# Four buffers in turn for the last weight chunks, a quarter's stores in pairs, and an earlier read of the slot table, in a fused convolution and expert kernel

## The chip, the cores and the metric

The kernel runs on one core of one Trainium2 chip. The metric is device time in microseconds (us) of one execution. The engines are named as in the profile: PE is TensorE (PEld its weight loads), DVE is VectorE, ACT is ScalarE, POOL is GpSimd and SP is SyncE, which computes nothing here and issues most of the DMAs.

## The reference

The input x has 2 sequences of 4096 rows of 512 values. With xn = layernorm(x):

```
s   = causal convolution of xn along the sequence, one kernel of 4096 taps per channel
      k[d,l] = sum_n p*beta*gamma*scale * q^l,  p = sigmoid(delta), q = 1 - p*sigmoid(alpha)
      plus xn * omega
g   = silu(expert layer of xn): gate logits xn @ Wg.T + bg, the best 2 of 8 experts,
      softmax over the two, out = sum of the two (xn @ We[e].T + be[e]) * weight
out = x + s * g
```

All values are float32. We is 8 matrices of 512 x 512.

## The kernel before

Rows are taken in 64 tiles of 128. The program has four stages.

**Stage 1** (to about 94 us) loads x into the tile XN, normalises it and computes the gate logits on PE.

**Stage 2** (about 94 to 317 us) is the convolution. The 512 channels are 64 groups g of 8; 16 groups are a quarter q. For each group PE multiplies with the group's Toeplitz tile (`within`, L1244; the tile is loaded by a DMA that ACT issues four groups ahead at L227, 256 KB, and completed at L621), computes states (`states`, L1229), and adds the part from earlier tiles (`before`, L1254), for which DVE has first to run a scan and a product (`carry`, L793 and L798). DVE copies the next group's input (`x_copy`, L808) where POOL and ACT do not. ACT writes the group's result s over XN (`s_back`, L626, semaphore `o_ev`).

Into this stage other work is woven, in an order written out by hand:

- *Chunks for the maxima.* To scale the expert weights to fp16 the kernel needs their greatest absolute value. The weights are read once in 32 chunks of 256 KB. SP issues chunk n at L313, DVE reduces it at L769 (`maxima`, semaphore `w_free`). Even chunks go to buffer 0 (in rhs2), odd ones to buffer 1 (in RT) up to n = 9 and to buffer 2 (R, groups 8 to 11) after that. SP issues chunk n once DVE has read chunk n - 2. DVE's list in `then(...)` says behind which group's carry each maximum stands: chunk 18 in group 21, 19 and 20 in group 22, 21 to 23 in 23, 24 to 26 in 24, 27 and 28 in 25, and 29 to 31 with `weight_max` in 26. DVE works in order, so a maximum that waits for its chunk holds up the carry of the next group.
- *Routing.* DVE computes the slot of every row; POOL writes the slot table to DRAM with 64 indirect DMAs (L443, semaphores `sc_done`).
- *Stores of s.* SP stores each quarter of s to DRAM in 8 pieces of 512 KB (`store_s`, L325, semaphores `s_out[q]`). Quarter 0's pieces alternate with chunks 18 to 25.
- *Expert weights in fp16.* From group 32 on (`W0 = 8` times 4), SP loads the weights again in 16 half experts h of 512 KB into two halves of `stage` (`half_expert`, L331), each once DVE has finished with half expert h - 2 (`lo_ready`). ACT makes the high part (L646) and DVE the low part (L847), one column block for each group, so two groups for each half expert. The results overwrite XN's quarters 0 and 1: so ACT waits for `s_out[0]` ahead of group 32 and for `s_out[1]` ahead of group 48. Quarter 1 is stored in one piece behind each of the half experts 2 to 9, quarter 2 in two pieces behind each of 10 to 13. Then SP reads the slot table into TB (L350, `s_tab`) and the biases into BE (L352, 2 MB), both behind half expert 15.

**Stage 3** (about 317 us to the end) is the expert layer: 80 tiles of 128 table slots, each of one pair of experts, in rounds of four. POOL gathers x and s by the slot table (L484, L490) and scatters the results (L502); before it can begin it waits for `s_out[2]`, the last `rg_ready` and `s_tab`, and before the first gather of s for all of `s_out`. PE transposes and multiplies (L1310, L1319, L1323), ACT and DVE do the rest.

SP issues its DMAs in program order, and a wait on SP holds up everything behind it.

Of the kernel before, what the change touches and what calls it, by code (L numbers as in the profile page):

```python
# [14 lines left out]
P = 128  # L15
D = 512
NB = 2
NT = 64
TPB = NT // NB
NS = 16  # L20
GC = P // NS
# [27 lines left out]
TAKEN = 10  # L49
# [8 lines left out]
def program(nc, x, delta, alpha, beta, gamma, omega, weT, be, wgT, bg, cst, tok, out):  # L58
    f32, i32, bf16, f16 = mybir.dt.float32, mybir.dt.int32, mybir.dt.bfloat16, mybir.dt.float16
    ALU, ACT, AX = mybir.AluOpType, mybir.ActivationFunctionType, mybir.AxisListType  # L60
    with ExitStack() as ctx:
# [3 lines left out]
        def sem(name):  # L65
            return ctx.enter_context(nc.semaphore(name))
# [10 lines left out]
        R = sb("R", [P, NG, P])  # L77
# [58 lines left out]
        def lanes(memory, *counts):  # L136
# [12 lines left out]
               R[:, GC:GC + 4].rearrange("p g j -> p (g j)").rearrange("p (u h) -> p u h", u=2)]  # L149
# [22 lines left out]
        w_in, w_free = [sem(f"w_in{u}") for u in range(2)], sem("w_free")  # L172
# [48 lines left out]
        def chunk_at(n):  # L221

            return 0 if n % 2 == 0 else 1 if n < TAKEN else 2

# [9 lines left out]
        def need(eng, semaphore, value):  # L234

            if not isinstance(value, int) or value > 0:
                eng.wait_ge(semaphore, value)
# [25 lines left out]
        def _(sp):  # L263
# [44 lines left out]
            def chunk(n):  # L308

                need(sp, w_free, n - 1)  # L310
                if n == TAKEN + 1:
                    sp.wait_ge(rg_ready, GC + 4)
                sp.dma_start(wch[chunk_at(n)], we_rows[:, n:n + 1, :].rearrange("p o (u h) -> p (o u) h", u=2)  # L313
                             ).then_inc(w_in[n % 2], 16)
# [26 lines left out]
            for h in range(2 * NE):  # L341
                half_expert(h // 2, h % 2)
                if 2 <= h < 10:
                    store_s(1, h - 2)
                elif 10 <= h < 14:
                    store_s(2, h * 2 - 20)
                    store_s(2, h * 2 - 19)
            for done in sc_done:
                sp.wait_ge(done, 8 * NT)
            sp.dma_start(TB, table.rearrange("(p i) f -> p i f", p=P)).then_inc(s_tab, 16)  # L350
# [382 lines left out]
        def _(v):  # L733
# [32 lines left out]
            def maxima(*chunks):  # L766
                for n in chunks:
                    v.wait_ge(w_in[n % 2], n // 2 * 16 + 16)
                    V_.tensor_reduce(wmax[:, n:n + 1], wch[chunk_at(n)], AX.XY, ALU.max,  # L769
                                     apply_absolute_value=True).then_inc(w_free, 1)  # L770
# [300 lines left out]
            then((tile_experts,), (maxima, 24, 25, 26))  # L1071
            then((maxima, 27, 28))
# [324 lines left out]
```

## Time and profile before

| what | us |
|---|---|
| median of 3 runs | 803.97 |
| lowest and highest of these | 802.89, 808.88 |
| the profiled execution's own time | 804.76 |
| its span, first to last instruction | 802.9 |
| PE busy in the span | 693.3 |
| DVE busy | 541.4 |
| ACT busy | 475.9 |
| POOL busy | 471.9 |

The page shows one execution. Busy time is an average over stages that have different limits, so the stretches of stage 2 have to be read by themselves. A time in brackets behind an instruction is the idle time of its engine just ahead of it, with what ended it.

### The profile page before, as it was taken

To read this page: it belongs to the slowest core of one execution; us is meant where nothing else is said; L and a number is where in the kernel's file an instruction comes from. 1 tells how busy PE (TensorE), PEld (TensorE's weight loads), DVE (VectorE), ACT (ScalarE), POOL (GpSimd) and SP (SyncE) were. 2 spreads that over 40 slices of the span, in tenths; PEclk is the share of its full clock that TensorE was granted. 3 is DMA by queue.
4 is the path that set the end of the run, shared out by engine and by line. 5 is a ranking of instruction groups with operands and counts; after the bars stand their busy time and mean duration, and the time that the engine had idled before them with its cause. 6 is when DMAs were issued, how large, how long until landed. Compare 5 with 4: busy or idle time off the path is not lost.

```text
span 802.9 us, 25974 instructions
## 1 busy us (share of the span) xinstructions
PE 693.3 (86%) x8618; PEld 394.8 (49%) x8619; DVE 541.4 (67%) x1093; ACT 475.9 (59%) x922; POOL 471.9 (59%) x765
## 2 busy tenths in 40 slices
PE   1898778765988686979999999998999999999993
PEld 1666555543655454434544444444554545454441
DVE  5888299964566463267777767776777777777673
ACT  2888756552688685446565555555556565555562
POOL 5863311157786005266667777776677777766775
PEclk9999989897899898989999999999999999999998
DMA  8993465697499798733333333343334333443320
GB/s 244 304 290 82 91 154 157 169 282 212 123 257 286 197 351 251 218 98 112 98 111 100 99 113 116 123 127 100 102 113 124 107 112 117 130 121 97 116 71 26
DMA packets 136462, 122.45 MB, mean 153 GB/s; under 512 B 13771, under 2 KB 117451, under 8 KB 136288
## 3 DMA queue, kind: packets, MB, share of 16 engines
q1 hardware_dynamic: 81952, 54.95, 24.7%
q0 software_dynamic: 21728, 50.64, 20.7%
q10 hardware_dynamic: 32736, 16.26, 8.2%
q8 instruction: 28, 0.46, 0.2%
q14 instruction: 18, 0.15, 0.1%
HBM read 97.01 MB, written 38.93 MB: 169 GB/s over the span
## 4 chain that ended last, share of the span: by engine, by line
POOL 28%; issue 28%; PE 11%; DMA 9%; DVE 8%; ACT 7%; DVEq 3%; SPq 3%; POOLq 2%; ACTq 1%
POOL XN L484 10%; POOL R L490 7%; POOL out L502 5%; POOL carrier L434 3%; DMA rhs<-in_weT 3%; PE pair L1184 2%; PE pair L1244 2%; PE pair L1254 2%; DMA R<-in_weT 2%; DVE wmax L769 2%; POOL Q L497 2%; ACT XN L551 2%; POOL Q L480 2%; DMA s_rows<-XN 2%; PE bank L1173 2%
## 5 line engine op out<-in xcount | busy, mean ns | idle before, releaser
L1319 PE MATMUL bank<-XN 128*128 x640 | 191.7, 381 | 0.0
L1319 PE MATMUL pair<-XN 128*128 x640 | 191.7, 381 | 0.0
L1323 PE MATMUL bank<-XN 128*128 x320 | 121.8, 381 | 0.0
L1323 PE MATMUL pair<-XN 128*128 x320 | 121.7, 380 | 0.0
L705 ACT ACTIVATE Tb<-XN,RT 128x512 f32 x160 | 106.8, 714 | 24.4 <-issue 20.0
L1110 DVE SCALAR_TENSOR_TENSOR Xg<-bank,RT,Tb 128x512 f32<-128x512 f32 x80 | 60.1, 751 | 88.0 <-PE pair L1323 88.0
L490 POOL DMA_INDIRECT R<-s_rows,Q x83 | 93.1, 1122 | 41.5 <-issue 25.8
L502 POOL DMA_INDIRECT out<-R,Q x80 | 89.4, 1118 | 46.3 <-issue 46.3
L484 POOL DMA_INDIRECT XN<-in_x,Q x83 | 86.8, 1046 | 49.8 <-issue 49.8
L691 ACT ACTIVATE XN<-XN,RT 128x512 f32<-128x512 f32 x82 | 66.6, 813 | 76.0 <-DMA XN<-in_x,Q 75.7
L698 ACT ACTIVATE XN<-bank 128x512 f16<-128x512 f32 x81 | 48.4, 597 | 101.6 <-PE bank L1310 99.4
L1319 PEld LDWEIGHTS pair<-XN 128*128 128x128 f16 x640 | 62.9, 98 | 76.5 <-issue 1.7
L1319 PEld LDWEIGHTS bank<-XN 128*128 128x128 f16 x640 | 63.0, 98 | 58.2 <-issue 1.0
L626 ACT ACTIVATE XN<-pair 128x512 f32<-128x512 f32 (+1 forms) x64 | 38.0, 594 | 66.9 <-PE pair L1254 65.8
L443 POOL DMA_INDIRECT slot_table<-TOK,SLOT x64 | 65.8, 1028 | 17.2 <-issue 17.2
L1097 DVE SCALAR_TENSOR_TENSOR XN<-bank,XN 128x512 f16<-128x512 f32 x81 | 56.0, 691 | 23.8 <-ACT XN L698 17.8
L1103 DVE TENSOR_TENSOR Tb<-Tb 128x512 f32<-128x512 f32 x80 | 55.4, 693 | 23.8 <-ACT Tb L705 23.8
L1229 PE MATMUL bank<-Xg,V 128*32 128x64 f32 x1024 | 32.1, 239 | 41.7 <-DVE Xg L808 29.6
L1173 PE MATMUL bank<-C,XN 128*128 128x128 f32 x256 | 43.9, 300 | 25.7 <-ACT XN L551 12.4
L1310 PE MATMUL bank<-C,XN 128*128 128x128 f32 x324 | 50.9, 281 | 16.1 <-ACT XN L691 13.6
L1123 DVE TENSOR_TENSOR rhs<-rhs,R 128x512 f32<-128x512 f32 x80 | 54.8, 685 | 8.5 <-DMA R<-s_rows,Q 7.5
L1126 DVE TENSOR_TENSOR R<-rhs,XN 128x512 f32<-128x512 f32 x80 | 55.4, 693 | 6.0
(173 smaller groups left out, 1181.6 us busy)
## 6 DMA issues: line engine op xcount, KB each, us to landing
XN<-in_x SPq DMA_DIRECT2D x64, 256.0 KB, 5.4
s_rows<-XN SPq DMA_DIRECT2D x32, 512.0 KB, 6.6
Q<-kr ACTq DMA_DIRECT2D x32, 256.0 KB
R<-in_weT SPq DMA_DIRECT2D x16, 512.0 KB, 5.8
Tb<-kr ACTq DMA_DIRECT2D x30, 256.0 KB
rhs<-in_weT SPq DMA_DIRECT2D x16, 256.0 KB
R<-in_weT SPq DMA_DIRECT2D x11, 256.0 KB
XN<-in_be SPq DMA_DIRECT2D x1, 2048.0 KB, 12.5
```

The costliest lines, as they stand in the source:

```text
L443: nc.gpsimd.indirect_dma_start(out=table, out_offset=bass.IndirectOffsetOnAxis(ap=SLOT[:, t:t + 1], axis=0), in_=TOK[:, t], in_offset=None ...
L484: nc.gpsimd.indirect_dma_start(out=xg[b], out_offset=None, in_=x_rows, in_offset=bass.IndirectOffsetOnAxis(ap=gix[:, b, 0:1], axis=0), bou ...
L490: nc.gpsimd.indirect_dma_start(out=sg[b], out_offset=None, in_=s_dram, in_offset=bass.IndirectOffsetOnAxis(ap=gix[:, b, 1:2], axis=0), bou ...
L502: nc.gpsimd.indirect_dma_start(out=out_rows, out_offset=bass.IndirectOffsetOnAxis(ap=oix[:, b:b + 1], axis=0), in_=og[b], in_offset=None, ...
L691: nc.scalar.activation(xm[b % 2], xg[b], ACT.Identity, bias=TB[:, bass.ds(n, 1), 4], scale=TB[:, bass.ds(n, 1), 5]).then_inc(xm_ready, 1)
L705: last = nc.scalar.activation(to, BE[:, bass.ds(e, 1), :].rearrange("p o h -> p (o h)"), ACT.Copy, scale=TB[:, bass.ds(n, 1), f])
L1097: V_.scalar_tensor_tensor(out=xmT[b][:, 1], in0=bank[b][:, :], scalar=XS, in1=xmT[b][:, 0], op0=ALU.mult, op1=ALU.subtract).then_inc(xlo_r ...
L1103: V_.tensor_tensor(ba[b], ba[b], bb[b], ALU.add).then_inc(b_used, 1)
L1110: V_.scalar_tensor_tensor(out=tt[b], in0=bank[2 + b][:, :], scalar=TB[:, bass.ds(n, 1), 6], in1=ba[b], op0=ALU.mult, op1=ALU.add).then_inc ...
L1173: last = nc.tensor.transpose(bank[t % 2][:, c * P:(c + 1) * P], XN[:, c, t], ident)
L1319: nc.tensor.matmul(bank[y + b][:, :], xmT[b][:, 0, c * P:(c + 1) * P], W16[:, bass.ds(e, 1), f, c].rearrange("p o h -> p (o h)"), start=(c ...
L1323: last = nc.tensor.matmul(bank[y + b][:, :], xmT[b][:, 1, c * P:(c + 1) * P], W16[:, bass.ds(e, 1), 0, c].rearrange("p o h -> p (o h)"), s ...
```

## The change

Three things change, all in what SP issues, with DVE's list following the first.

1. The list `CHUNK_AT` gives each chunk's buffer. Chunks 0 to 17 stay where they were. Chunks 18 to 31 take four buffers in turn, numbers 3, 4, 0 and 2; 3 and 4 are R's groups 12 to 15 and 16 to 19, free once ACT has copied these groups away (`rg_ready`). SP issues a chunk once DVE has read the chunk that was last in the same buffer, which from chunk 22 on is n - 4. Each buffer has its own semaphore. One maximum moves in DVE's list: chunk 26 from group 24 to group 25.
2. Quarter 1 of s is stored in two pieces behind each of the half experts 2 to 5, in place of one behind each of 2 to 9.
3. The slot table is read behind the stores that follow half expert 13, ahead of half experts 14 and 15, in place of behind them.

```diff
-TAKEN = 10
+CHUNK_AT = [0, 1] * 5 + [0, 2] * 4 + [3, 4, 0, 2] * 3 + [3, 4]
...
-               R[:, GC:GC + 4].rearrange("p g j -> p (g j)").rearrange("p (u h) -> p u h", u=2)]
+               ] + [R[:, g:g + 4].rearrange("p g j -> p (g j)").rearrange("p (u h) -> p u h", u=2)
+                    for g in (GC, GC + 4, GC + 8)]
...
-        w_in, w_free = [sem(f"w_in{u}") for u in range(2)], sem("w_free")
+        w_in, w_free = [sem(f"w_in{u}") for u in range(5)], sem("w_free")
...
-        def chunk_at(n):
+        def earlier(n):
 
-            return 0 if n % 2 == 0 else 1 if n < TAKEN else 2
+            return [m for m in range(n) if CHUNK_AT[m] == CHUNK_AT[n]]
...
-                need(sp, w_free, n - 1)
-                if n == TAKEN + 1:
-                    sp.wait_ge(rg_ready, GC + 4)
-                sp.dma_start(wch[chunk_at(n)], we_rows[:, n:n + 1, :].rearrange("p o (u h) -> p (o u) h", u=2)
-                             ).then_inc(w_in[n % 2], 16)
+                b, same = CHUNK_AT[n], earlier(n)
+                if same:
+                    sp.wait_ge(w_free, same[-1] + 1)
+                elif b >= 2:
+                    sp.wait_ge(rg_ready, GC + 4 * (b - 1))
+                sp.dma_start(wch[b], we_rows[:, n:n + 1, :].rearrange("p o (u h) -> p (o u) h", u=2)
+                             ).then_inc(w_in[b], 16)
...
-                if 2 <= h < 10:
-                    store_s(1, h - 2)
+                if 2 <= h < 6:
+                    store_s(1, h * 2 - 4)
+                    store_s(1, h * 2 - 3)
                 elif 10 <= h < 14:
                     store_s(2, h * 2 - 20)
                     store_s(2, h * 2 - 19)
-            for done in sc_done:
-                sp.wait_ge(done, 8 * NT)
-            sp.dma_start(TB, table.rearrange("(p i) f -> p i f", p=P)).then_inc(s_tab, 16)
+                if h == 13:
+                    for done in sc_done:
+                        sp.wait_ge(done, 8 * NT)
+                    sp.dma_start(TB, table.rearrange("(p i) f -> p i f", p=P)).then_inc(s_tab, 16)
...
-            then((tile_experts,), (maxima, 24, 25, 26))
-            then((maxima, 27, 28))
+            then((tile_experts,), (maxima, 24, 25))
+            then((maxima, 26, 27, 28))
```

On SP, from quarter 0's first store on, the order before was this (`s_rows<-XN` is a piece of s, the others are chunks 18 to 22; in brackets the semaphore that SP waits for):

```order
L325 DMA s_rows<-XN 128x8x128 [waits o_ev]
L313 DMA rhs<-in_weT 128x2x256 [waits w_free]
L325 DMA s_rows<-XN 128x8x128 [waits o_ev]
L313 DMA R<-in_weT 128x512 [waits w_free]
L325 DMA s_rows<-XN 128x8x128 [waits o_ev]
L313 DMA rhs<-in_weT 128x2x256 [waits w_free]
L325 DMA s_rows<-XN 128x8x128 [waits o_ev]
L313 DMA R<-in_weT 128x512 [waits w_free]
L325 DMA s_rows<-XN 128x8x128 [waits o_ev]
L313 DMA rhs<-in_weT 128x2x256 [waits w_free]
```

Now the same place on SP is this:

```order
L328 DMA s_rows<-XN 128x8x128 [waits o_ev]
L316 DMA R<-in_weT 128x512 [waits rg_ready]
L328 DMA s_rows<-XN 128x8x128 [waits o_ev]
L316 DMA R<-in_weT 128x512 [waits rg_ready]
L328 DMA s_rows<-XN 128x8x128 [waits o_ev]
L316 DMA rhs<-in_weT 128x2x256 [waits w_free]
L328 DMA s_rows<-XN 128x8x128 [waits o_ev]
L316 DMA R<-in_weT 128x512 [waits w_free]
L328 DMA s_rows<-XN 128x8x128 [waits o_ev]
L316 DMA R<-in_weT 128x512 [waits w_free]
```

Nothing moved in the row itself; chunks 18 and 19 now wait for ACT's copies of R in place of a maximum, and every later chunk for a maximum that stands earlier in DVE's list.

On SP, the half experts 2 to 5 (`R<-in_weT`, 512 KB) and the pieces of quarter 1 stood before like this:

```order
L331 DMA R<-in_weT 128x2x512 [waits lo_ready]
L325 DMA s_rows<-XN 128x8x128 [waits o_ev]
L331 DMA R<-in_weT 128x2x512 [waits lo_ready]
L325 DMA s_rows<-XN 128x8x128 [waits o_ev]
L331 DMA R<-in_weT 128x2x512 [waits lo_ready]
L325 DMA s_rows<-XN 128x8x128 [waits o_ev]
L331 DMA R<-in_weT 128x2x512 [waits lo_ready]
L325 DMA s_rows<-XN 128x8x128 [waits o_ev]
```

Now they stand like this, up to half expert 10:

```order
L334 DMA R<-in_weT 128x2x512 [waits lo_ready]
L328 DMA s_rows<-XN 128x8x128 [waits o_ev] x2
L334 DMA R<-in_weT 128x2x512 [waits lo_ready]
L328 DMA s_rows<-XN 128x8x128 [waits o_ev] x2
L334 DMA R<-in_weT 128x2x512 [waits lo_ready]
L328 DMA s_rows<-XN 128x8x128 [waits o_ev] x2
L334 DMA R<-in_weT 128x2x512 [waits lo_ready]
L328 DMA s_rows<-XN 128x8x128 [waits o_ev] x2
L334 DMA R<-in_weT 128x2x512 [waits lo_ready] x5
```

The four pieces that stood behind half experts 6 to 9 have moved up, and these four half experts have no store between them.

On SP, the end of stage 2 before, from half expert 13 on (`RT<-slot_table` is the slot table, `XN<-in_be` the biases):

```order
L331 DMA R<-in_weT 128x2x512 [waits lo_ready]
L325 DMA s_rows<-XN 128x8x128 [waits o_ev] x2
L331 DMA R<-in_weT 128x2x512 [waits lo_ready] x2
L350 DMA RT<-slot_table 128x768 [waits sc_done1,sc_done0]
L352 DMA XN<-in_be 128x4096 [waits s_out2]
```

And now:

```order
L334 DMA R<-in_weT 128x2x512 [waits lo_ready]
L328 DMA s_rows<-XN 128x8x128 [waits o_ev] x2
L355 DMA RT<-slot_table 128x768 [waits sc_done1,sc_done0]
L334 DMA R<-in_weT 128x2x512 [waits lo_ready] x2
L357 DMA XN<-in_be 128x4096 [waits s_out2]
```

The table's read and its wait for the scatters moved past the last two half experts.

## Rows read from the trace of the kernel before

**Rows 1.** The page: the span's busy time by engine.
```profile
PE 693.3 (86%) x8618; PEld 394.8 (49%) x8619; DVE 541.4 (67%) x1093; ACT 475.9 (59%) x922; POOL 471.9 (59%) x765
```

**Rows 2.** Stretches of stage 2: length, busy time by engine, clock, DMA share, GB/s.
```profile
168.60:200.40 31.80, 15.20 (x427) 10.61 (x427) 15.23 (x40) 10.16 (x29) 25.08 (x31) 0.84 0.88 240
200.40:215.00 14.60, 13.01 (x360) 9.31 (x362) 7.02 (x28) 7.70 (x21) 11.68 (x14) 0.77 0.44 133
...
278.30:300.70 22.40, 19.03 (x682) 13.29 (x680) 15.16 (x39) 20.13 (x50) 0.00 (x0) 1.00 1.13 350
```

**Rows 3.** Waits of DVE, 168 to 202 us: total, times, longest.
```profile
DVE wmax L769 <- DMA rhs<-in_weT: 9.3, 6, 2.8
DVE wmax L769 <- DMA R<-in_weT: 6.3, 5, 1.8
```

**Rows 4.** The chain of work that ended last, 168 to 204 us: start, length.
```profile
168.70 3.80 DMA rhs<-in_weT
...
173.23 5.68 DMA rhs<-in_weT
...
191.05 2.54 DMA R<-in_weT
...
194.47 4.75 DMA R<-in_weT
```

**Rows 5.** SP's issues in order of time, 154 to 200 us: start, length.
```profile
154.91 0.44 SPq L325 DMA_DIRECT2D s_rows<-XN  x1
157.05 0.37 SPq L313 DMA_DIRECT2D rhs<-in_weT  x1
...
180.06 0.50 SPq L325 DMA_DIRECT2D s_rows<-XN  x1
```

**Rows 6.** DVE in order of time: carries of groups 22, 27, 32, last maximum.
```profile
168.59 0.32 DVE L793 TENSOR_TENSOR_SCAN SC<-small,bank 128x32 f32<-128x32 f32 x2
...
199.24 0.69 DVE L769 TENSOR_REDUCE wmax<-R 128x1 f32<-128x512 f32 x1 [1.30 <-DMA R<-in_weT]
...
200.42 0.32 DVE L793 TENSOR_TENSOR_SCAN SC<-small,bank 128x32 f32<-128x32 f32 x2
...
214.98 0.33 DVE L793 TENSOR_TENSOR_SCAN SC<-small,bank 128x32 f32<-128x32 f32 x2 [1.07 <-PE bank L1229]
```

**Rows 7.** DMA queues and issues, 272 to 295 us (q1 SP's, q10 ACT's).
```profile
q1 hardware_dynamic: 7270, 5.15, 74.5%
q10 hardware_dynamic: 3696, 1.84, 27.5%
...
R<-in_weT SPq DMA_DIRECT2D x4, 512.0 KB, 6.5
```

**Rows 8.** The same, 221 to 244 us.
```profile
R<-in_weT SPq DMA_DIRECT2D x5, 512.0 KB, 5.2
```

**Rows 9.** ACT in order of time, at group 48.
```profile
267.57 0.34 ACT L599 ACTIVATE V<-bank 128x64 f32<-128x64 f32 x2 [6.09 <-DMA s_rows<-XN]
```

**Rows 10.** DVE in order of time: carries of groups 44, 48 and 52.
```profile
249.00 0.33 DVE L793 TENSOR_TENSOR_SCAN SC<-small,bank 128x32 f32<-128x32 f32 x2
...
260.34 0.33 DVE L793 TENSOR_TENSOR_SCAN SC<-small,bank 128x32 f32<-128x32 f32 x2
...
278.26 0.33 DVE L793 TENSOR_TENSOR_SCAN SC<-small,bank 128x32 f32<-128x32 f32 x2
```

**Rows 11.** ACT in order of time: half expert 14's first use.
```profile
303.57 0.72 ACT L646 ACTIVATE XN<-R,scl 128x512 f16<-128x512 f32 x1 [1.41 <-DMA R<-in_weT]
```

**Rows 12.** POOL in order of time: last scatter, first use of the slot table.
```profile
255.81 0.96 POOL L443 DMA_INDIRECT slot_table<-TOK,SLOT  x1 [0.30 <-issue]
...
309.48 0.18 POOL L480 COPY Q<-RT 128x2 int32<-128x2 int32 x1 [2.64 <-DMA RT<-slot_table]
```

**Rows 13.** SP's issues in order of time, around the end of stage 2.
```profile
290.68 3.17 SPq L325 DMA_DIRECT2D s_rows<-XN  x2
```

**Rows 14.** Waits of the whole span: total, times, longest.
```profile
POOL R L490 <- DMA s_rows<-XN: 15.7, 1, 15.7
```

More of the change, by code:

```diff
@@ L767, in maxima @@
                 for n in chunks:
-                    v.wait_ge(w_in[n % 2], n // 2 * 16 + 16)
-                    V_.tensor_reduce(wmax[:, n:n + 1], wch[chunk_at(n)], AX.XY, ALU.max,
+                    v.wait_ge(w_in[CHUNK_AT[n]], len(earlier(n)) * 16 + 16)
+                    V_.tensor_reduce(wmax[:, n:n + 1], wch[CHUNK_AT[n]], AX.XY, ALU.max,
                                      apply_absolute_value=True).then_inc(w_free, 1)
```

## The prediction

> **What bounds the kernel now.** I read the page first: PE is busy for 86% of the span, DVE for 67% [rows 1]. That is an average over stages, and stage 3, where PE works nearly without a gap, isn't touched by the change. So I cut stage 2 into stretches [rows 2]. The reader is to see there that from 168.6 to 200.4 us PE works 15.20 of 31.80 us and DVE 15.23, though the convolution should keep them going, and that DMA moves 240 GB/s, well under the 350 GB/s that it reaches from 278.3 to 300.7 us. Next the waits of DVE in that stretch [rows 3]: its eleven idle times ahead of a maximum, all ended by the landing of a chunk, come to 9.3 + 6.3 = 15.6 us. DVE works in order, so each holds up the carry of the next group, and with it PE.
>
> Then the chain of waits [rows 4], which says why the chunks are late. It alternates between a maximum and a chunk's flight: with one buffer freed at a time each flight begins when a read ends. A flight takes 2.54 us at best, 4.75 in the quiet part, and 5.68 with a store of s ahead of it. Two more flights in the air is what the change buys.
>
> The second place is group 48, where ACT sits idle for 6.09 us until quarter 1 is stored [rows 9]. The carries of groups 44, 48 and 52 stand at 249.00, 260.34 and 278.26 [rows 10]: four groups take 11.34 us undisturbed and 17.92 with the wait, 6.6 more.
>
> The third is small: half expert 14 is waited for by ACT for 1.41 us [rows 11], and POOL waits 2.64 us for the slot table [rows 12].
>
> **Part 1, the chunks.** No instruction is added; each chunk is still one SP issue of 0.34 to 0.37 us. What counts is when chunk 31 lands. SP's queue works off its DMAs in the order of issue, so I add up bytes. With both queues full, all DMA moves 350 GB/s [rows 2]. ACT's Toeplitz tiles, 0.262 MB for each group, take their part: at 2.9 us a group 90 GB/s (80 measured where SP's queue was full too: 1.84 MB in 23 us [rows 7]). That leaves 260 GB/s for SP: 1.0 us for a chunk, 2.0 for a piece of s.
>
> Quarter 0 can be stored from 154.91 [rows 5]. Before, chunks 18 to 20 and the pieces between them were spread out by the wait for n - 2. Now 18 and 19 have buffers of their own, and 20 and 21 wait for reads that are over by 160. So SP issues five pieces and four chunks (3.67 MB) by about 160; with 1.8 us until the first bytes (2.54 less the 0.75 that 256 KB take at 350 GB/s) they have all landed at 156.7 + 14.1 = 170.8. Chunk 22 follows the maximum of 18 (its read ended at 168.68, where the chain has the next chunk issued at 168.70 [rows 4]), lands at 171.8, and then in order: piece 5 at 173.8, chunk 23 at 174.9, piece 6 at 176.9, chunk 24 at 177.9, piece 7 at 179.9, chunk 25 at 180.9, and one chunk a microsecond until chunk 31 at 187.0.
>
> DVE against that: its work from the carry of group 22 at 168.59 to that of group 27 at 200.42 [rows 6] is 31.8 - 15.6 = 16.2 us. Without any wait it would be through at 184.8. It meets a late chunk at 24 (0.6 us), at 25 (2.3), and at 31 (some 0.4), and reads chunk 31 at 187.1 in place of 199.24: **12.1 us earlier**. Bounds: 15.6 if no chunk is late, 7 if SP's queue gets only 220 GB/s (7.86 MB from 156.7 on take 35.7 us, to 192.4). The queues have not been seen full for 30 us while POOL scatters, so I keep both ends.
>
> What follows gains a little. From group 27 to 32, five groups, the carries take 14.56 us [rows 6], at a granted clock of 0.77 [rows 2], a mix of 1.2 and 2.4 GHz after PE had stood still; at 11.34 / 4 = 2.83 us a group [rows 10] it would be 14.2, less where DVE has no low part to make. I take **0.6 us** (0 to 1.5).
>
> The Trainium skill speaks for less here in one rule and for more in another. "DMA: Bandwidth & Descriptors" puts HBM's limit for a core at about 358 GB/s (Specifications): by that SP's queue would have 268 and chunk 31 would land at 186.0, an estimate from that page that changes the sum by a microsecond. The same page says that a DMA costs about 2 us fixed plus its bytes at 436 GB/s (Anatomy of one DMA), 2.6 us for a chunk as an estimate; the trace's shortest flight, 2.54 us, agrees, and if latency alone were the limit four flights would hide all of it, which is rival 2.
>
> **Part 2, quarter 1 in pairs.** The eight pieces now stand behind half experts 2 to 5, which SP issued at 5.65 us intervals, so they are issued over some 20 us and stored some 15 us ahead of group 48. The wait is gone: **6.6 us** (6.1 to 6.6). The cover is DMA time. A half expert, two pieces and two tiles are 2.1 MB in 5.65 us, 371 GB/s, over the 350 that go through, so SP's queue falls behind by about 0.3 us each time. The kernel shows that very load with quarter 2: flights of half experts of 6.5 us [rows 7] against 5.2 with one piece [rows 8], SP blocked for up to 3.17 us in issuing [rows 13], and yet ACT waited only after the fourth pair, the 1.41 us [rows 11]. In quarter 1 POOL's scatters run beside it until 255.81 [rows 12]. I charge **0.5 us** (0 to 2.8, twice the 1.41). Queued behind a late half expert are ACT's power copy and low half of the next group; PE waits for those.
>
> **Part 3, the table.** It moves ahead of half expert 14: 384 KB at 350 GB/s is 1.1 us more in front of a DMA that was waited for already. POOL's 2.64 us go, but hide nothing: ACT takes the first gathered x only when stage 2 is over. What POOL's earlier gathers do is to leave the last pieces of s alone; these end the start of stage 3, where POOL waits 15.7 us for them [rows 14]. I charge 1.1 and give back 0.6: **+0.5 us** (-0.8 to +1.5). The wait for the scatters is free: they end at about 256 at POOL's own pace, and SP comes by after the pair that began at 290.68 [rows 13], some 20 us earlier now, so at about 274. If the margin of 18 us went, half expert 14 would wait for POOL.
>
> **The sum.** 12.1 + 0.6 + 6.6 - 0.5 - 0.5 = 18.3 us off. Against the profiled execution's own 804.76 that is 786.5; that execution lay 0.8 above the median of the runs, so **785.7 us**.
>
> **Rivals.**
>
> 1. *DMA is the bound and not the flights.* The mix of stores, tiles and scatters gives SP less than 260 GB/s. For it: from 168.6 to 200.4 only 240 GB/s moved in all. Against: there SP's queue often stood empty. At 220 GB/s part 1 gives 7 and the whole 13: 791. Chance 0.17.
> 2. *Only latency counts*, by the page's fixed cost. All of 15.6 goes, the clock gives 1 us more: 22 off, 782. Against: SP's 7.86 MB and eleven tiles, 10.7 MB in 30 us, need 350 GB/s whatever the latency. Chance 0.10.
> 3. *The pairs starve the half experts.* Each load from 3 to 6 is waited for by 1.4 us or more, 5.6 in all, and part 2 gives 1: 791. Against: quarter 2's pairs. Chance 0.08.
> 4. *Part 1 does nothing.* SP is in order; if the pieces in front, five deep, hold SP's issue so long that chunks 22 and up come no sooner, only parts 2 and 3 are left: 798. Against: the pieces were issued in 0.43 to 1.28 us each. Chance 0.04.
> 5. *Slower: the Toeplitz tiles are late.* SP's queue, full for 30 us, crowds out ACT's; a tile has four groups of time, and PE, ACT and DVE all stop for it. From 155 to 187 eleven groups need a tile each; the saving of 18 us is gone once each comes 1.7 us late, that is at a rate below 0.262 MB / 4.6 us = 57 GB/s, for the whole stretch; at 50 each tile takes 5.2 us, 2.3 more than 2.9, and the whole is 785.7 + 25 = 811. Against: 80 GB/s beside a full SP queue [rows 7], with no waits for tiles. Chance 0.02.
>
> **How the numbers follow.** The forecast (782.5 to 789) has 0.59, and gives the time. The range takes in rivals 1 and 2 and most of 3, so 780.5 to 792.5. About 1%, 8 us, can be told from no change. Faster by more than that holds the forecast and rivals 1 to 3: 0.94. Rival 4 lies within 1%, 0.04; rival 5 is 0.02.
>
> **What would show it.** Step by step: DVE's waits for chunks from 168 us on fall from 15.6 to about 3 us, and SP's and ACT's queues move 330 GB/s or more from 157 to 180; the maximum of chunk 31 starts near 187; no wait for a store ahead of group 48, and four groups there take 11.3 us; ACT waits no more than about 1 us for half expert 6 and some 2.5 us for 14; POOL no longer waits for the table; stage 2 ends near 298 in place of 316.6, and from there on the trace is the old one, shifted. I am wrong if DVE still waits 8 us or more for chunks, if ACT waits for half experts 3 to 6, or if PE waits for tiles between 157 and 187.

## The result, and the profile after

The kernel after takes 793.94 us (median of 4 runs, 793.11 to 794.97), the kernel before 803.43 beside it (4 runs, 802.69 to 808.88). The ratio is 0.9868, 95% interval 0.9823 to 0.9913: faster by 1.3%. I had forecast 785.7, and the range ended at 792.5. The sign was right and the size was not: 18.3 us were to go, and 9.5 went between the medians, 11.2 between the two profiled executions (804.76 and 793.58). The step table below is made from those two.

The page's busy times, to set against [rows 1]:
```profile
PE 691.9 (87%) x8618; PEld 393.6 (50%) x8619; DVE 540.2 (68%) x1093; ACT 476.2 (60%) x922; POOL 472.7 (60%) x765
```
Nobody works more or less than before; what went is idle time. The stretches (length, busy time of PE, weight loads, DVE, ACT, POOL, clock, DMA share, GB/s) say where it went. The first is groups 22 to 27, the second 27 to 32, the third 43 to 48, the fourth 52 to 60 [rows 2]:
```profile
168.00:190.15 22.15, 14.04 (x396) 9.92 (x384) 15.10 (x41) 9.71 (x27) 17.21 (x21) 0.77 0.98 293
190.15:205.85 15.70, 13.42 (x428) 9.88 (x427) 6.94 (x27) 9.25 (x26) 12.70 (x15) 0.89 0.60 157
237.83:255.15 17.32, 14.03 (x425) 10.37 (x425) 9.87 (x25) 12.50 (x32) 12.69 (x16) 0.80 0.80 192
266.40:288.80 22.40, 19.01 (x682) 13.26 (x682) 15.11 (x38) 20.14 (x50) 0.00 (x0) 1.00 1.12 344
```
DVE's carries in order of time mark the same points (groups 22, 27, 32, then 42, 48 and 52, for [rows 6, 10]), with the maximum of chunk 25 and the last three between them:
```profile
168.00 0.32 DVE L798 TENSOR_TENSOR_SCAN SC<-small,bank 128x32 f32<-128x32 f32 x2
...
182.88 0.69 DVE L774 TENSOR_REDUCE wmax<-R 128x1 f32<-128x512 f32 x1 [2.43 <-DMA R<-in_weT]
...
187.64 2.00 DVE L774 TENSOR_REDUCE wmax<-R 128x1 f32<-128x512 f32 x3
...
190.15 0.33 DVE L798 TENSOR_TENSOR_SCAN SC<-small,bank 128x32 f32<-128x32 f32 x2
...
205.85 0.33 DVE L798 TENSOR_TENSOR_SCAN SC<-small,bank 128x32 f32<-128x32 f32 x2 [1.62 <-PE bank L1234]
...
234.03 0.32 DVE L798 TENSOR_TENSOR_SCAN SC<-small,bank 128x32 f32<-128x32 f32 x2
...
255.15 0.33 DVE L798 TENSOR_TENSOR_SCAN SC<-small,bank 128x32 f32<-128x32 f32 x2
...
266.39 0.33 DVE L798 TENSOR_TENSOR_SCAN SC<-small,bank 128x32 f32<-128x32 f32 x2
```

| stretch | before | after | change | forecast |
| --- | --- | --- | --- | --- |
| to group 22 | 168.6 | 168.0 | -0.6 | 0 |
| groups 22 to 27: chunks | 31.8 | 22.15 | -9.7 | -12.1 |
| 27 to 32: clock | 14.6 | 15.7 | +1.1 | -0.6 |
| 42 to 48: charge for the pairs | 17.1 | 21.1 | +4.0 | +0.5 |
| 48 to 52: wait for stores | 17.9 | 11.2 | -6.7 | -6.6 |
| 60 to 63, and all behind it: table | 504.1 | 504.8 | +0.7 | +0.5 |
| whole, with stretches left out | 804.8 | 793.6 | -11.2 | -18.3 |

(32 to 42 and 52 to 60 are equal within 0.1.) So three lines are off: the chunks gave 2.4 less, the stretch behind them 1.7 less, and the pairs cost 3.5 more.

The waits of DVE, 150 to 202 us (total, times, longest), answer to [rows 3]; PE's in the same stretch has a new one:
```profile
DVE wmax L774 <- DMA R<-in_weT: 5.1, 3, 2.4
...
PE pair L1249 <- issue: 2.3, 1, 2.3
...
DVE wmax L774 <- DMA rhs<-in_weT: 1.0, 2, 0.8
```
DVE waits 6.1 us for chunks where it waited 15.6; the three waits of my sum come to 3.3. ACT in order of time shows the half experts. These are numbers 5, 6 and 14; the last answers to [rows 11]:
```profile
236.26 0.72 ACT L651 ACTIVATE XN<-R,scl 128x512 f32 x1 [0.37 <-DMA R<-in_weT]
...
244.26 0.72 ACT L651 ACTIVATE XN<-R,scl 128x512 f32 x1 [2.62 <-DMA R<-in_weT]
...
292.65 0.72 ACT L651 ACTIVATE XN<-R,scl 128x512 f16<-128x512 f32 x1 [2.33 <-DMA R<-in_weT]
```
The wait of 6.09 us for s at group 48 [rows 9] is gone, as forecast. Now half expert 6, behind the last pair, comes 2.62 us late, and PE waits for the half tile that ACT owes it behind that (waits from 234 to 256 us):
```profile
PE pair L1249 <- ACT Tb L626: 2.4, 1, 2.4
```
PE's granted clock was 1.00 up to that stop and is 0.50 behind it, so the third stretch above has 0.80:
```profile
245.00:250.00 5.00, 4.12 (x94) 3.05 (x98) 3.54 (x9) 4.45 (x10) 3.11 (x5) 0.50 0.41 80
```

SP's issues of the pairs (start, length), the half expert behind the last one, then the table:
```profile
212.02 1.09 SPq L328 DMA_DIRECT2D s_rows<-XN  x2
...
217.66 1.66 SPq L328 DMA_DIRECT2D s_rows<-XN  x2
...
223.29 2.48 SPq L328 DMA_DIRECT2D s_rows<-XN  x2
...
229.52 2.94 SPq L328 DMA_DIRECT2D s_rows<-XN  x2
234.14 26.98 SPq L334 DMA_DIRECT2D R<-in_weT  x5
```
Each pair takes longer to issue than the last: the queue fills up, as my 371 GB/s of load against 350 of capacity, both estimates from the rows before, would have it. Half expert 6 is issued at 234.14 and used at 244.26, 10.1 us later.

What it meets on the way is the row that my sum lacked. Four windows with stores, chunks and tiles, and three without stores:
```profile
155.00:160.00 5.00, 5.00 (x187) 3.91 (x182) 4.45 (x11) 3.95 (x10) 1.07 (x1) 0.89 0.99 301
160.00:165.00 5.00, 4.58 (x182) 3.31 (x174) 4.76 (x8) 3.26 (x12) 1.07 (x1) 1.00 1.12 318
165.00:170.00 5.00, 3.67 (x152) 2.77 (x143) 4.12 (x15) 3.79 (x11) 1.36 (x2) 1.00 1.14 339
170.00:175.00 5.00, 4.04 (x148) 2.72 (x150) 3.77 (x11) 2.88 (x11) 3.99 (x4) 1.00 1.13 323
181.50:183.00 1.50, 0.64 (x24) 0.40 (x16) 0.12 (x1) 1.01 (x2) 1.20 (x2) 0.50 1.07 389
241.60:244.20 2.60, 1.73 (x49) 0.96 (x38) 0.34 (x1) 0.03 (x1) 1.96 (x3) 1.00 1.18 200
290.40:292.60 2.20, 1.42 (x41) 0.80 (x29) 0.00 (x0) 0.00 (x0) 0.76 (x2) 1.00 1.23 194
```
The DMA engines are as busy at 200 GB/s as they are at 344. It isn't loads as such: at 181.5 the chunks, with next to nothing beside them, run at 389. The queues (packets, MB, share of the 16 engines) in that window:
```profile
q1 hardware_dynamic: 358, 0.55, 98.3%
```
and from 241.6 to 244.2, where half expert 6 and Toeplitz tiles share them:
```profile
q10 hardware_dynamic: 514, 0.25, 66.4%
q1 hardware_dynamic: 129, 0.26, 48.1%
```
A tile's packet of 512 bytes takes 0.664 x 16 x 2.6 us / 514 = 54 ns, a weight packet of 2 KB 155 ns. From 266.4 to 288.8 the tiles' 4,218 packets took 31.7%, which makes 27 ns each. So the same packet takes twice as long beside weights alone as beside weights and stores. The weights need not be many: in the last window, 290.4 to 292.6, at 194 GB/s, 696 packets are of tiles and 49 of weights,
```profile
q10 hardware_dynamic: 696, 0.34, 104.1%
q1 hardware_dynamic: 49, 0.08, 19.4%
```
and from 196 to 197 us, where two tiles have queued up and no weight packet is in flight, 383 packets of tiles take 96.8%, 40 ns each, at 195 GB/s and a share of 1.01. A tile that lands by itself (e8_h0_late, 192 to 194) needs 30 ns for a packet.

### The profile page after: what moved, and what is told of

It is laid out like the page before. It is cut to its first block, busy times and chain, and to the rows that moved or that the text cites. A ratio compares the mean times of both kernels' runs of the same rounds, so it can differ in the third digit from the quotient of the medians.

```text
span 791.8 us, 25973 instructions
## 1 busy us (share of the span) xinstructions
PE 691.9 (87%) x8618; PEld 393.6 (50%) x8619; DVE 540.2 (68%) x1093; ACT 476.2 (60%) x922; POOL 472.7 (60%) x765
## 4 chain that ended last, share of the span: by engine, by line
POOL 28%; issue 28%; PE 12%; DMA 8%; DVE 7%; ACT 6%; DVEq 3%; SPq 3%; POOLq 2%; ACTq 1%
POOL XN L489 9%; POOL R L495 7%; POOL out L507 5%; DMA R<-in_weT 4%; POOL carrier L439 3%; PE pair L1249 3%; PE pair L1259 2%; PE pair L1189 2%; ACT XN L556 2%; POOL Q L502 2%; POOL Q L485 2%; DVE wmax L774 2%; DMA XN<-in_x,Q 2%; DVE rhs L803 2%; PE bank L1178 2%
## 5 line engine op out<-in xcount | busy, mean ns | idle before, releaser
L1102 DVE SCALAR_TENSOR_TENSOR XN<-bank,XN 128x512 f16<-128x512 f32 x81 | 56.0, 692 | 23.2 <-ACT XN L703 17.1
L1121 DVE SCALAR_TENSOR_TENSOR Xg<-pair,RT,Xg 128x512 f32<-128x512 f32 x80 | 59.4, 743 | 0.1
## 6 DMA issues: line engine op xcount, KB each, us to landing
XN<-in_be SPq DMA_DIRECT2D x1, 2048.0 KB, 12.1
```

What stands on the lines that cost most here:

```text
L1102: V_.scalar_tensor_tensor(out=xmT[b][:, 1], in0=bank[b][:, :], scalar=XS, in1=xmT[b][:, 0], op0=ALU.mult, op1=ALU.subtract).then_inc(xlo_r ...
L1121: V_.scalar_tensor_tensor(out=tt[b], in0=bank[4 + b][:, :], scalar=TB[:, bass.ds(n, 1), 7], in1=tt[b], op0=ALU.mult, op1=ALU.add).then_inc ...
```

## The experiments

Executions of one kernel lie up to 6.5 us from its median (e2_pairs, 794.01 to 805.37), so single executions are read by the length of a stretch, not by their time. A stretch isn't free of noise either: the profiled executions of after and of after_again, the same kernel, have 15.7 and 14.7 us for groups 27 to 32, 21.1 and 20.9 for 42 to 48. "g42-48" is the time between the carries of groups 42 and 48. The theories' letters stand for other theories in e1 to e8 than in e9 to e16.

**The three parts alone.** e1_chunks is the kernel before with only the four buffers, e2_pairs with only the pairs, e3_table with only the earlier table, e5_chunks_pairs with the first two.

> The chunks in four buffers alone, with quarter 1's stores and the table's read as before. Theory A (each part keeps its own price): the carry of group 27 comes about 10 us earlier than before, the wait for quarter 1 ahead of group 48 is back at about 6 us, no half expert is late in between, and the time is about 9 to 10 us under before, near 794.5. Theory B (the chunks' gain is given back later by the pairs' lateness, which the chunks bring on): then this kernel, without pairs, is clearly under the changed one, 791 or less.

> Quarter 1 in pairs alone. Theory A (the pairs overfill SP's queue by themselves): half experts 5 and 6 are waited for by ACT by about 3 us in all although the chunks run as before, the 6.5 us of group 48 are gone, and 2 to 3 us remain, near 801. Theory B (the pairs are late only because of what the chunks change ahead of them): no wait for a half expert in quarter 1, and 6 us gained, near 797.5.

> The slot table's read ahead of half experts 14 and 15, alone. Theory A (it costs about what it gives): ACT's wait for half expert 14 grows from 1.4 to about 2.3 us, POOL no longer waits for the table, and the time stays within 1 us of before. Theory B (POOL's earlier start helps the beginning of stage 3): 1.5 us or more faster.

> Chunks and pairs, with the table's read back behind half expert 15. Theory A (the table costs a microsecond at half expert 14 and gives about as much back at POOL): ACT's wait for half expert 14 falls from 2.3 to about 1.4 us or less and the time stays within 1 us of the changed kernel. Theory B (the table ahead of the last half experts was a loss): 1.5 us or more under it.

| kernel | us | ratio to before, 95% | chunk waits | g42-48 | g48-52 |
| --- | --- | --- | --- | --- | --- |
| e1_chunks | 795.07 | 0.9894 (0.9846 to 0.9943) | 6.5 | 17.1 | 18.4 |
| e2_pairs | 800.51 | 0.9951 (0.9914 to 0.9988) | 16.1 | 21.2 | 11.2 |
| e3_table | 803.02 | 0.9997 (0.9972 to 1.0022) | 15.2 | 17.0 | 18.4 |
| e5_chunks_pairs | 794.14 | 0.9858 (0.9830 to 0.9886) | 6.7 | 21.6 | 11.2 |

The parts add up within the noise, and the table's worth, either way, is too small to be seen. What matters most is e2_pairs: DVE and PE run as late there as before, and still ACT waits for a half expert:
```profile
251.94 0.72 ACT L647 ACTIVATE XN<-R,scl 128x512 f32 x1 [2.52 <-DMA R<-in_weT]
```
The pairs starve the half experts by themselves; part 1 has no share in it. In e1_chunks g42-48 is 17.1 again and the wait for s is back in full (6.09 us). So the pairs cost 4.0 to 4.5 us for the 6.7 to 7.2 that they win.

**The pairs spread out.** e4_spread is the kernel after with:
```
-                if 2 <= h < 6:
-                    store_s(1, h * 2 - 4)
-                    store_s(1, h * 2 - 3)
+                if 2 <= h < 8:
+                    for j in ([0], [1, 2], [3], [4, 5], [6], [7])[h - 2]:
+                        store_s(1, j)
```


> The changed kernel with quarter 1's eight pieces behind half experts 2 to 7 as 1, 2, 1, 2, 1, 1 in place of 2, 2, 2, 2. Theory A (SP's queue falls behind because four pairs stand in a row): no wait or under 0.5 us for half experts 5 and 6, quarter 1 still stored before group 48, and about 4 us under the changed kernel, near 790. Theory B (what is late is the half experts' own flight beside the scatters, whatever stores stand there): the waits of 3 us stay, and the time stays near 794.

It took 787.8 us, 0.9812 of before (0.9762 to 0.9861). ACT waits for no half expert in quarters 1 and 2 but number 14. The carries of groups 42, 48 and 52:
```profile
233.25 0.32 DVE L798 TENSOR_TENSOR_SCAN SC<-small,bank 128x32 f32<-128x32 f32 x2
...
250.30 0.33 DVE L798 TENSOR_TENSOR_SCAN SC<-small,bank 128x32 f32<-128x32 f32 x2
...
261.54 0.33 DVE L798 TENSOR_TENSOR_SCAN SC<-small,bank 128x32 f32<-128x32 f32 x2
```
17.05 and 11.24 us: the charge of 4 us is gone and the gain at group 48 kept. At the same point the engines move more:
```profile
240.00:243.00 3.00, 2.92 (x134) 2.22 (x127) 2.29 (x7) 2.59 (x10) 2.33 (x3) 1.00 1.14 294
```
A single piece behind every second half expert and two behind the others is 1.33 pieces on average: 1.75 MB in 5.65 us, 309 GB/s, under the capacity, and a store is in flight beside each half expert.

**Is it the scatters?** e6_pause is e5_chunks_pairs with POOL's scatters held from step 8 until group 46 is evicted.

> As the one with chunks and pairs, but POOL stops its scatters after half of them until group 45 is done, so that none runs beside the pairs of quarter 1. Theory A (the pairs are too much by themselves, the scatters add a part): half experts 5 and 6 are waited for by 1.5 to 2 us in place of about 3. Theory B (the scatters are the whole cause): no wait. Theory C (they do nothing): 3 us as before. The scatters end near 290 us and the table comes late, so the time as a whole may be longer; what counts is groups 42 to 48.

One execution, 792.68 us: g42-48 is 21.1 (21.6 in e5_chunks_pairs), and ACT waits 2.3 us for half expert 6, though POOL scatters nothing from 212 to 248 us. The scatters have no share in the loss that this can show.

**Chunks: are the stores ahead of them the cause?** e7_s0_late moves quarter 0's last three pieces, 1.57 MB, behind chunk 31:
```
             for j in range(8):
-                store_s(0, j)
+                if j < 5:
+                    store_s(0, j)
                 chunk(GPQ + 2 + j)
             for n in range(GPQ + 10, 4 * NE):
                 chunk(n)
+            for j in range(5, 8):
+                store_s(0, j)
```


> The changed kernel with the last three pieces of quarter 0 stored behind chunk 31 in place of between chunks 22 to 25. Theory A (the chunks left late are late because of the bytes of s ahead of them in SP's queue): DVE's waits for chunks fall from 6.1 to 2 us or less, groups 22 to 27 take about 18 us in place of 22.2, and the time is about 4 us under the changed kernel, near 790. Theory B (each chunk's own flight, four in turn, is the limit): the waits stay at 5 us or more and so does the time.

791.9 us, 0.9814 of before (0.9779 to 0.985), and by its profile the chunks gained next to nothing: DVE still waits 5.4 + 0.4 us, and groups 22 to 27 take 21.5. At 260 GB/s for SP those bytes were 6 us of its queue. With the stores gone from the stretch a flight still takes 7.21 us. The chain of waits (start, length), and the window that it spans:
```profile
172.71 7.21 DMA R<-in_weT
```
```profile
175.60:179.80 4.20, 1.99 (x41) 1.23 (x45) 2.63 (x7) 0.69 (x3) 2.90 (x3) 0.86 1.16 198
```
With the stores, capacity went too. This is where the constant of 350 fell.

**PE's pause in group 30.** PE stands for 2.28 us of "issue" at 196.4, that is, for nothing that a semaphore shows:
```profile
198.64 0.54 PE L1249 MATMUL pair<-Xg,Tb 128*32 128x64 f32 x24 [2.28 <-issue]
```
Half experts 0 and 1 (1.05 MB) are issued at 189.68, right behind the chunks, and have landed by 195.2, a microsecond before PE stops. e8_h0_late puts one wait ahead of half expert 0:
```
             for h in range(2 * NE):
+                if h == 0:
+                    sp.wait_ge(o_ev, 30)
                 half_expert(h // 2, h % 2)
```


> The changed kernel with half experts 0 and 1 loaded only once group 29 is done. Theory A (PE's pause of 2.3 us in group 30, in which it waits for nothing that the profile shows, is code that is fetched behind these two loads): the pause goes, groups 27 to 32 take about 12.5 us in place of 15.7, and the time is 2 to 3 us under the changed kernel, near 791. Theory B (the pause has nothing to do with the loads): it stays, and so does the time.

789.31 us, 0.978 (0.9753 to 0.9808). The pause is gone. Groups 27 to 32 take 14.3 us and not 15.7, but the kernel after itself has 14.7 in its second profile, and e6_pause, with a pause of 1.66 us, has 14.2; so what the pause costs isn't settled by this stretch. Of the 4.8 us between this kernel and e5_chunks_pairs (the kernel after but for the table, on the same chip), most is not located: g42-48 is 19.7, with a wait of 1.99 for half expert 6, but groups 22 to 27 and 32 to 42 are 1.2 and 0.9 longer, in a profiled execution (792.35) that is the slowest of its four.

What PE waits for, the trace does show. Among the DMA queues of 190 to 200 us stands one packet of 16 KB of an instruction queue:
```profile
q8 instruction: 1, 0.02, 0.9%
```
It is in flight from 195.7 to 197.1 us. In all eleven traces that have the pause at full length (1.38 to 3.36 us) and in the two with a rest of it (e11_both 0.67, e14_both_near 0.24), PE goes on 1.3 to 1.5 us after this packet has landed. By and large, the later the packet starts, the longer PE stands: it starts 0.1 us behind group 30's first product in the kernel after (pause 2.28) and 1.5 behind it in e7_s0_late (3.36), 1.1 ahead of it in e11_both, 1.4 ahead in e14_both_near, and 4.9 ahead in e8_h0_late, where there is no pause. So by all signs PE waits for its next instructions, though no row says that this queue is PE's. What makes the packet start late is open. The two loads seem to have a part in it: the three kernels that hold them back have pauses of 0 (e8), 0.67 (e11) and 0.24 us (e14). But e12_rows_near, which issues them at 193.25 us, right behind its chunks, has no pause either (the packet starts 2.2 us ahead).

**Tiles from elsewhere.** From here on the question is why weights and tiles without stores are slow. The tiles of these kernels hold other numbers. A tile is 64 x 8 pieces of 512 bytes; the expectations say 64 x 16, a slip that changes nothing in them.
```
-        kr_top = bass.AP(kr.tensor, 0, [[1, HP], [2 * P, D], [1, P]])
+        kr_top = bass.AP(x.tensor, 0, [[61440, HP], [512, D], [1, P]])   (e9_tiles_apart)
+        kr_top = bass.AP(kr.tensor, 0, [[0, HP], [2 * P, D], [1, P]])    (e10_tiles_same)
```


> The kernel after, but each Toeplitz tile's 64 x 16 pieces of 512 bytes are read from x, at distinct addresses that are multiples of 512 bytes, where the kernel reads them from kr at starts that move by 4 bytes from partition to partition and overlap. As many pieces, as many bytes; the tiles hold other numbers, so s isn't the convolution's, and which tokens go to which expert changes with it: only stage 2 is to be read. Theory A (it is how kr is read that makes the queues slow where few stores of s run beside it, 155 to 210 GB/s with the DMA engines full): the stretches of tiles and weights alone reach 280 GB/s or more, ACT's wait of 2.6 us for half expert 6 falls under 1, g42-48 is 18 or less, and DVE's chunk waits fall from 6.1 to 3 or less. Theory B (pieces of 512 bytes and 1 or 2 KB go at this rate from wherever they are read, and the capacity follows the mix of sizes): DMA share and rate stay as they are, g42-48 at 20 or more and the chunk waits at 5 or more.

> The kernel after, but all 64 partitions of a Toeplitz tile read the same 16 pieces of 512 bytes of kr, at starts that are multiples of 1,024 bytes: no start is off a boundary, and the addresses overlap more than before. As many pieces, as many bytes; the tiles hold other numbers, so s isn't the convolution's: only stage 2 is to be read. If Theory A holds because of the starts (4 bytes apart), this kernel is as fast in stage 2 as e9_tiles_apart: g42-48 at 18 or less. If it holds because many pieces come from the same addresses, this one stays as slow as the kernel after, or is slower: g42-48 at 20 or more. Under Theory B both are as the kernel after.

**Weights side by side.** The weights lie in memory as `[4][8][128][512]`, so that a chunk is one block of 256 KB; in the kernel after the 2 KB of neighbouring partitions lie 64 KB apart.

> The kernel after, but the expert weights lie in memory by block of 128 rows, so that the 128 pieces of 2 KB of a chunk, and of a half expert's half, follow one on the other; before, one partition's piece lay 64 KB behind the last one's. Same number, size and order of DMAs, same results. Theory C (the pieces of 2 KB are slow because they lie 64 KB apart; in the kernel after some 150 ns each where only loads are in flight, 218 GB/s over 16 queues' engines, and that is what took the place of my constant 350): loads alone reach 300 GB/s or more, DVE's chunk waits fall from 6.1 to 3.5 or less, g22-27 to 20, ACT's wait for half expert 6 to under 1, g42-48 to 18 or less, and the time is 787 to 789. Theory D (loads as such are slow where no stores run beside them, wherever they lie): the stretches of loads alone stay at 200 GB/s, g42-48 at 20 or more, and the time within 1.5 us of the kernel after.

> The kernel before with the weights laid out as in e12_rows_near. Theory C: a chunk's flight in the quiet part falls from 4.75 to some 3 us, so DVE's chunk waits fall from 15.6 to about 10 and the time to about 797; the change (e12 against this one) is then worth some 9 us. Theory D: the time of the kernel before, within 2 us.

**Packets of 1 KB, and both addresses at once.**

> The kernel after, but each Toeplitz tile is read from kr as 256 pieces of 1 KB and not as 512 of 512 bytes: as many bytes, half the packets, from the same place. The tiles hold other numbers, so s isn't the convolution's; only stage 2 is to be read. Theory E (where loads share the engines, each packet costs by its count: 54 ns for 512 bytes beside weights, 27 beside stores): the stretches of loads without stores rise from 200 to 280 GB/s or more, ACT's wait for half expert 6 falls to 1 us or less, g42-48 to 18, DVE's chunk waits to 4. Theory D (loads alone move about 200 GB/s, in packets of any size): 200 GB/s again, a packet of 1 KB takes twice as long, g42-48 at 20 or more and chunk waits at 5 or more.

> e9_tiles_apart and e12_rows_near together: the tiles read from x at distinct, aligned addresses and the weights laid out without the stride of 64 KB, so that no load of stage 2 has its old addresses. The tiles hold other numbers, so s isn't the convolution's; only stage 2 is to be read. If the addresses of either stream alone suffice to slow both, only this kernel shows it: 280 GB/s or more in the stretches of loads alone, g42-48 at 18 or less. Theory D: 200 GB/s, and g42-48 at 20 or more.

The window of each just ahead of half expert 6's landing, in the order e9, e10, e12, e15, e16:
```profile
243.20:246.40 3.20, 2.40 (x85) 1.63 (x85) 0.93 (x2) 0.65 (x3) 2.58 (x4) 1.00 1.18 195
```
```profile
242.00:244.60 2.60, 2.15 (x81) 1.38 (x69) 0.75 (x2) 0.45 (x3) 2.12 (x4) 1.00 1.27 169
```
```profile
243.40:247.20 3.80, 2.72 (x88) 1.81 (x86) 1.06 (x2) 0.83 (x3) 2.88 (x4) 1.00 1.21 164
```
```profile
238.80:241.20 2.40, 2.32 (x92) 1.62 (x84) 1.71 (x5) 1.07 (x4) 2.10 (x2) 1.00 0.99 183
```
```profile
241.60:244.20 2.60, 2.29 (x85) 1.52 (x77) 0.88 (x2) 0.59 (x3) 2.12 (x4) 1.00 1.16 180
```

| kernel | us | wait for half expert 6 | g42-48 | chunk waits |
| --- | --- | --- | --- | --- |
| after | 793.58 | 2.6 | 21.1 | 6.1 |
| e9_tiles_apart | 796.07 | 2.7 | 21.1 | 6.7 |
| e10_tiles_same | 794.77 | 2.4 | 20.3 | 6.7 |
| e12_rows_near | 796.12 | 3.0 | 21.1 | 8.6 |
| e15_tiles_1k | 792.29 | 2.8 | 21.2 | 6.3 |
| e16_both_moved | 791.41 | 2.2 | 20.3 | 7.7 |

(Profiled executions.) All of them stay at 164 to 195 GB/s, none shortens a wait by more than 0.4 us, and g42-48 by no more than 0.9: theory A of e9, C of e12 and E of e15 fall. D is what they leave, though not as I had put it, since chunks alone reach 389: it is the tiles without stores that are slow, beside weights and also, where two of them have queued up (196 to 197 us), without weights. One thing was the same in all of these kernels and wasn't varied: each tile is written to 64 of the 128 partitions. By the median of its runs e12 is at 793.98 (0.9855, 0.9826 to 0.9883), and e13, the kernel before with that layout, at 803.71 (0.9988, 0.9965 to 1.0011). In e15 a packet of twice the bytes takes 0.742 x 16 x 2.4 us / 371 = 77 ns:
```profile
q10 hardware_dynamic: 371, 0.35, 74.2%
q1 hardware_dynamic: 40, 0.08, 20.6%
```
That is more than 54, but not twice. So fewer and larger packets do speed up the tiles themselves, and yet the half expert beside them got only 0.08 MB in that window, and was as late as ever.

The Trainium skill's "DMA: Bandwidth & Descriptors" has two rules that made these kernels worth a run. By one (How a descriptor splits into AXI transactions) a read that starts off a 256-byte boundary costs extra beats, which the tiles of the kernel after do; by the other (Latency and other measured facts) copies run slower when their rows lie large powers of two apart, 512 KB and more in its table. Neither accounts for the slow windows here: aligned tiles ran at 195 and 169 GB/s, and weights without the 64 KB step at 164.

**The better version.** e11_both takes the edits of e4 and e8 together, after_again is the kernel after once more on the same chip, and e14_both_near adds the layout of e12 to e11.

> The kernel after with two edits at once: quarter 1's eight pieces of s stored 1, 2, 1, 2, 1, 1 behind half experts 2 to 7 (as in e4_spread), and SP waits for group 30's evictions before it issues half expert 0 (as in e8_h0_late). If the two costs lie apart (the first the waits for half experts 5 and 6 in groups 42 to 48, 4.0 us; the second PE's pause in group 30, 1.4 us), the gains add: about 5 us less than the kernel after on the same chip, near 788, with g42-48 at 17.1 and g27-32 at 14.3. The rival is that half experts which start later push the queue's work into groups 42 to 48 again: then g42-48 is 19 or more and the time that of e4_spread or above it.

> The kernel after once more, unchanged, beside the other kernels of this call on one chip, so that they are compared with it and not only with the kernel before. Every theory expects a ratio of about 0.987 again and, in the profile, g22-27 at 22.2 and g42-48 at 21.1.

> e11_both (quarter 1's stores spread over half experts 2 to 7, half expert 0 held until group 30 is done) with the weights laid out as in e12_rows_near. Theory C: of what the layout gives only the chunk waits are left to win, about 2.5 us off 786.5, so 784. Theory D: 786.5 as before.

| kernel | us | ratio to before, 95% |
| --- | --- | --- |
| after_again | 793.03 | 0.9836 (0.9771 to 0.9902) |
| e11_both | 786.49 | 0.9769 (0.9708 to 0.9830) |
| e14_both_near | 786.16 | 0.9768 (0.9748 to 0.9789) |

Together the two edits take 6.5 us off the kernel after on the same chip. In e11's profile groups 27 to 32 take 13.1 us (after_again 14.7) and g42-48 17.0 (20.9), so each gain is there in its own stretch. By time the sum can't be told: e8's ratio alone, 0.978, is as low as that of both. The time of e11 is near my forecast for the change itself, 785.7, by repairs that my sum had taken for free. The chunk waits, 6.2 us, are still in it.

## Why the prediction was right and wrong

- **What bounds the kernel: right.** DVE's waits for chunks and ACT's for the stores at group 48 were the two places from which time came. Stage 3 moved as it was: the time behind group 63's carry is 491.1 before and 491.3 after.
- **Part 1, 12.1 us: the mechanism right, the size not (9.7).** The step that failed is "with both queues full, all DMA moves 350 GB/s". From 155 to 175 us, with the engines at 0.99 to 1.14, the rates are 301, 318, 339 and 323 in four stretches of 5 us. The shortfall to 350 adds up to (49 + 32 + 11 + 27) x 5 us = 0.60 MB, or 2.3 us at SP's 260. My sum counted bytes only from 156.7 on; without the first stretch it is 0.35 MB or 1.3 us. Number 25 was read at 182.88, where I had it land at 180.9: so the rate accounts for 1.3 to 2.3 us, and these 2.0 lie within that. The rest stays as late: chunk 31, the third of the reads that begin at 187.64, is read near 189.0 in place of 187.1. Bounds of 7 and 15.6 held it.
- **The clock, -0.6 forecast, +1.1 measured.** The granted clock did rise, from 0.77 [rows 2] to 0.89. But the stretch has PE's pause in it, 2.28 us behind a late packet of instructions, a wait for which my sum had no term. 14.7 us in after_again says that some of the 1.7 is noise.
- **Part 2's gain, 6.6: right** (6.7). So was the reason, stores issued early over 20 us.
- **Part 2's charge, 0.5: this is the largest miss (4.0).** I had the right sum, 371 GB/s against 350, and set it aside because quarter 2's pairs caused only 1.41 us of wait [rows 11]. Two things were wrong with that. A wait of ACT there isn't the whole cost: PE stops with it, and then works for a while at the lower clock (0.50 from 245 to 250, where e4_spread, without the stop, has 1.00), so 3.0 us of waits went with 4.0 of time. And behind the last pair the half expert and the tiles are without stores, where 200 GB/s pass and not 350. My upper bound, 2.8, came from doubling the 1.41, and so was too low too.
- **Part 3, +0.5: right by size** (+0.7), and too small to be told in e3_table. The wait for half expert 14 went from 1.41 to 2.33, as I had it (2.5).
- **The rivals.** Rival 1 (the DMA capacity is the bound) and rival 3 (the pairs starve the half experts) both came true in part, and each was priced as if alone, at 791. The measured 793.94 holds some of both. The range reached only to single rivals, and no chance was given to both. They aren't independent: both say that the queue carries less than 350.
- Rival 2 names a fixed cost from "DMA: Bandwidth & Descriptors" of the Trainium skill. The section gives its sum for DMAs that GpSimd issues, and these are SP's; the 2.54 us are the trace's own.
- Of the three signs by which I would be wrong, one came in full: ACT waits for half experts 5 and 6. DVE's waits stayed under 8. Of the third there is a trace: at 166.67 us ACT had waited 1.16 us for a tile, and PE 0.5 us for ACT behind it. So rival 5 had little in it, but not nothing.

## What to carry to other kernels

The bandwidth to reckon with belongs to the mix in flight. Read it from a stretch with the same mix; the DMA engines' busy share doesn't tell it (here 1.12 at 344 GB/s and 1.18 at 200). When a queue is asked for more than passes, the cost isn't spread: here most of it fell on the first load behind the last burst, so spread the burst. If an engine stands still for nothing that a semaphore shows, look for a packet of an instruction queue that lands shortly before it goes on. If two rivals come from one cause, price them together.

## What the hardware showed that I had not expected

- Weights and Toeplitz tiles in flight together, without stores, move 164 to 200 GB/s with the DMA engines at a share of 0.99 to 1.27, and two tiles without weights 195 from 196 to 197 us; chunks alone, in 181.5 to 183.0, move 389, and the mix with stores 344 for 22 us. Where the pieces lie, and how far apart, doesn't lift that (e9, e10, e12, e16), nor does halving the number of the tiles' packets (e15). Why tiles are slow without stores stays open. It wasn't tried to issue both from one queue, nor to write the tiles to all 128 partitions.
- Taking 1.57 MB of stores out of the way of the chunks (e7) won 0.6 us of 6.
- PE stopped for 2.28 us with no semaphore to wait for, and went on 1.5 us after a 16 KB packet of an instruction queue had landed. By and large, the later that packet started, the longer the stop (0.24 to 3.36 us over thirteen traces). One wait on SP, ahead of two loads of 512 KB, removed it or left at most 0.7 us of it.
